# A language-model layer on eight cores: the first tile's feed-forward product moved behind the attention products, the last tile's centring moved to ScalarE

**Profiler page.** How to read it: one execution, slowest core, us unless ns; L and a number is a source line. 1 busy time by engine, 2 the same in 40 slices (tenths; PEclk the granted TensorE clock), 3 DMA queues, 4 the chain that set the end, 5 groups by cost and what they waited for, 6 DMA issues and landing times.

```text
span 92.7 us, 1312 instructions; the slowest of 8 cores (89.6 to 92.7 us)
## 1 busy us (share of the span) xinstructions
PE 79.2 (85%) x452; PEld 64.2 (69%) x452; DVE 64.1 (69%) x116; ACT 43.4 (47%) x93; POOL 50.9 (55%) x75
## 2 busy tenths in 40 slices
PE   5959942999968999999999996999999999998420
PEld 5836622888837867887799986989999867862310
DVE  0170658358769968987999169978557737989990
ACT  4024040957795929666182201232259558547200
POOL 5038749523996878878800520069953603589900
PEclk9999999999999999999999999999999999999999
DMA  1989520899989200000000000000000000110036
GB/s 14 279 173 284 219 80 0 228 258 309 271 249 324 68 0 4 0 0 7 7 0 0 0 0 0 0 0 0 7 0 0 0 0 0 39 74 0 0 119 220
DMA packets 4214, 7.49 MB, mean 81 GB/s; under 512 B 944, under 2 KB 1968, under 8 KB 4208
## 3 DMA queue, kind: packets, MB, share of 16 engines
q1 hardware_dynamic: 3648, 6.63, 24.9%
q10 hardware_dynamic: 432, 0.52, 1.7%
q0 software_dynamic: 128, 0.26, 1.0%
HBM read 6.36 MB, written 1.05 MB: 80 GB/s over the span
## 4 chain that ended last, share of the span: by engine, by line
PE 36%; DMA 17%; DVE 15%; issue 12%; POOL 10%; ACT 6%; SPq 1%; DVEq 0%; POOLq 0%
DMA raw_vo<-in_wvo 9%; PE acc L638 6%; PE acc L728 6%; PE tr L777 5%; DMA idx<-in_x_idx 4%; DVE ex L1140 4%; POOL wvo_lo L335 4%; POOL xs L315 3%; PE acc L751 3%; DMA xs<-in_emb,idx 3%; PE tok L777 3%; PE acc L804 3%; PE acc L796 3%; PE acc L797 2%; ACT wvo_hi L445 2%
## 5 line engine op out<-in xcount | busy, mean ns | idle before, releaser
L335 POOL TENSOR_TENSOR wvo_lo<-raw_vo,wvo_hi 128x512 fp32r<-128x512 f32 x6 | 8.4, 1418 | 4.8 <-ACT wvo_hi L445 4.8
L445 ACT ACTIVATE wqk_hi<-acc 128x512 fp32r<-128x512 f32 x8 | 4.8, 598 | 13.2 <-PE acc L751 6.7
L638 PE MATMUL acc<-zt_hi,qk_hi 128*128 128x256 f32 x32 | 9.2, 287 | 0.0
L638 PE MATMUL acc<-zt_hi,qk_lo 128*128 128x256 f32 x32 | 9.0, 281 | 0.0
L638 PE MATMUL acc<-zt_lo,qk_hi 128*128 128x256 f32 x32 | 9.0, 281 | 0.0
L445 ACT ACTIVATE wqk_hi<-raw_qk 128x1024 fp32r<-128x1024 f32 (+1 forms) x4 | 3.8, 951 | 9.4 <-DMA raw_qk<-in_wqk 9.4
L315 POOL DMA_INDIRECT xs<-in_emb,idx x4 | 5.5, 1368 | 4.7 <-DMA idx<-in_x_idx 3.9
L375 POOL TENSOR_SCALAR raw_qk<-raw_qk 128x512 f32<-128x512 f32 x4 | 3.4, 840 | 6.9 <-issue 6.9
L500 ACT ACTIVATE zt<-tok,bet,gam 128x128 f32<-128x128 f32 x16 | 6.0, 459 | 2.4 <-PE tok L740 2.4
L915 DVE TENSOR_TENSOR wqk_lo<-acc,wqk_hi 128x512 fp32r<-128x512 f32 x8 | 5.3, 671 | 1.9 <-ACT wqk_hi L445 1.9
L751 PE MATMUL acc<-vo_hi,zt_hi 128*128 128x512 f32 x16 | 6.4, 399 | 0.0
(11 more groups left out here) (185 smaller groups left out, 248.5 us busy)
## 6 DMA issues: line engine op xcount, KB each, us to landing
raw_vo<-in_wvo SPq DMA_DIRECT2D x4, 512.0 KB, 9.5
raw_qk<-in_wqk SPq DMA_DIRECT2D x3, 512.0 KB, 5.9
raw_qk<-in_ffn_w SPq DMA_DIRECT2D x1, 1024.0 KB, 9.0
out<-raw_vo SPq DMA_DIRECT2D x3, 256.0 KB, 2.1
raw_qk<-in_wqk SPq DMA_DIRECT2D x1, 256.0 KB, 4.1
raw_qk<-in_wqk ACTq DMA_DIRECT2D x1, 256.0 KB, 4.3
pos_sb<-in_pos SPq DMA_DIRECT2D x1, 256.0 KB
fb_bc<-in_ffn_b SPq DMA_DIRECT2D x1, 256.0 KB, 9.2
```

Of the source, the lines that this page charges most:

```text
L335: pool.tensor_tensor(wvo_lo[:, c, a, :], raw_vo[:, c, a, :], wvo_hi[:, c, a, :].bitcast(F32), ALU.subtract).then_inc(wvo_lo_ready, 1)
L445: return act.activation(dst, src, ACT.Copy, **kw)
L638: ins = pe.matmul(out_ap, l, r, start=(n == 0), stop=(n == len(terms) - 1))
```

**Starting point.**

| | us |
|---|---|
| time before, median of 3 runs (range) | 99.83 (99.09 to 99.97) |
| the profiled execution's own time | 94.49 |
| its span on the slowest core | 92.7 |
| spans of the eight cores | 89.6 to 92.7 |
| PE, PE weight loads busy | 79.2, 64.2 |
| VectorE (DVE), ScalarE (ACT), GpSimd (POOL) busy | 64.1, 43.4, 50.9 |
| last attention product's passes end | 82.3 |
| last output addition on VectorE | 89.47 to 90.21 |

**Computes.**

```python
h = tok(x)                                   # embeddings, convolution, soft positions: [8, 512, 512]
h = h + attn(layernorm(h))
h = h + ffn(layernorm(h))

def attn(x):                                 # residual = x
    x_norm = normalise(x) * gamma + beta
    q, k, v = x_norm @ qkv                   # 512 columns each
    scores = where(causal, q @ k.T * scale, -inf)
    return softmax(scores) @ v @ o_proj + x

def ffn(x):                                  # int8 weights and rows
    x_scale = maximum(max(abs(x), axis=2) / 127, 1e-12)
    x_q = clip(round(x / x_scale), -128, 127)
    acc = x_q @ w_q.T                        # w_q: rounded weight, w_scale: per output column
    return acc * x_scale * w_scale + bias
```

**Change tried.** The feed-forward product of tile 0 is issued behind the last attention product instead of between two of them, and the three keep-warm products are gone. Its dequantisation on VectorE and its output addition on GpSimd move behind it. The centring of the last tile is issued on ScalarE instead of VectorE, ahead of the quantised copy of tile 2, which changes places with the scaling of tile 1.

```diff
@@ GpSimd @@
             ffn_rstd(0)
             add_bias(1)
             ffn_rstd(1)
-            add_out(0)
             ffn_rstd(2)
             add_bias(2)
             add_bias(3)
+            add_out(0)
             dequantise_second()
             ffn_rstd(3)
             add_out(1)
@@ ScalarE, centre(n) @@
                 i = LATE[n]
                 act.wait_ge(h2_ready, n + 1)
+                if i == LAST:
+                    act.wait_ge(y_ready, NT - 1)
                 act.activation(y[:, i, :], h2[:, i, :], ACT.Identity, bias=hsum[:, i:i + 1], scale=-float(T))\
                    .then_inc(y_ready, 1)
@@ ScalarE @@
             square_sum(2)
             round_row(2)
+            centre(3)
+            qt_quantised(2, NT)
             scale_second()
-            qt_quantised(2, NT)
             square_sum(3)
             qt_quantised(3, NT // 2)
@@ TensorE @@
-            def keep_warm(count):
-
-                for _ in range(count):
-                    pe.matmul(s_bank[LATE[0]][:, :], q_t[:, 0, cols(LATE[0])], w_t[:, 0, :], start=True, stop=True)
@@ TensorE @@
             scores(3)
             p_t(2)
-            feed_forward(0)
             attend_hi(2, range(2))
             p_t(3)
             attend_hi(2, range(2, 3))
             q_transposes(1)
             attend_lo(2)
             attend(3)
+            feed_forward(0)
+            rounded_transposes(2)
             feed_forward(1)
-            rounded_transposes(2)
-            keep_warm(3)
             feed_forward(2)
             rounded_transposes(3)
             feed_forward_last()
@@ VectorE, centre(n) @@
-                if n == 2:
-                    dve.wait_ge(y_ready, 2)
+                dve.wait_ge(y_ready, 2)
@@ VectorE @@
             row_reciprocal(3)
             dequant_scale(0)
-            dequantise(0)
             pt_lo_part(3)
             residual_sum(2)
             centre(2)
@@ VectorE @@
             dequant_scale(1)
             residual_sum(3)
-            centre(3)
+            dequantise(0)
             dequant_scale(2)
             quant_max(3)
             quant_scale(3)
```

**Forecast.** PE sets the pace until the last attention product ends at 82.3 us, then the last tile's chain through VectorE and GpSimd. Terms +1.3 and -0.1 sum to +1.2 us on 99.83 us: 101.0 us, range 100.0 to 101.9.

**Outcome.** The kernel now needs 1.5% more time.

| | before | changed |
|---|---|---|
| median of 10 runs (range), us | 95.72 (95.05 to 99.97) | 98.59 (96.32 to 101.01) |
| the profiled execution's own time | 94.49 | 95.52 |
| its span on the slowest core | 92.7 | 93.7 |
| last residual sum starts on VectorE | 82.36 | 82.16 |
| last output addition ends on VectorE | 90.21 | 91.19 |

The changed kernel is slower: the ratio to the kernel before is 1.015, with a 95% interval of 1.008 to 1.022. Both kernels have executions at 95.0 to 97.3 us (six of ten before, five changed) and executions at 99.0 to 101.1 us (in these some cores of the changed kernel show a mean granted clock near 0.84), and the ratio compares executions of the former kind alone, while the medians in the table are of all ten.

What follows compares the result with a forecast made beforehand.

Steps and rivals of the forecast that it cites:

- The base: Time of the kernel before, 99.83 us, on which the forecast of 101.0 us stands.
- The GpSimd term: On GpSimd, the moved first-tile addition (about 1.27 us) delays the last variance power from 86.98 to near 88.3 us.
- The way from there to the end: VectorE takes the last scale before the third tile's addition, which ends near 90.0 instead of 88.75 us; +1.3 us.
- The rounding: VectorE's last-tile rounding starts near 85.2 instead of 84.79 us, yet ends near 86.3 us again, behind GpSimd's addition.
- The centring: Last tile's centring leaves VectorE (0.50 us) for ScalarE (about 0.72 us); the later rounding start is mostly hidden.
- The PE term: Taking the first tile's feed-forward product from between PE's attention products gains 0.1 us, as it filled a gap.
- a way to a faster kernel: PE's 1.03 us gained whole, VectorE's rounding and third addition 1.0 and 0.6 us less: 98.5 us; faster 0.06.

**Why the direction was right and the time was wrong.**

The main cause of the loss is the place of the first tile's output addition in GpSimd's list. It had run in idle time; now it stands between the last bias addition and the second tile's dequantisation, and all that GpSimd does behind it ends later. Among this is the variance power, the power of -1/2 that GpSimd takes of the last tile's variance and that VectorE needs for the last scale. Moved alone in the kernel before, it puts the end of the last output addition back from 7.85 to 9.19 us, counted from the start of the last residual sum on VectorE, and gives a ratio of 1.017 (1.010 to 1.025); the whole change gives 9.01 us and 1.015 (1.008 to 1.022).

**The base, wrong.** The prediction put its +1.2 us on 99.83 us, the median of three runs, and said 101.0 us, with 100.0 as the lowest. Over ten runs the median of the kernel before is 95.72 us, and that of the changed kernel 98.59. The step that failed is this choice, not the difference: the three runs, 99.09 to 99.97 us, lay at the upper end of the ten (95.05 to 99.97), and the profiled execution's own time of 94.49 us stood in the same table, 5 us below them. The sum on the median of 95.72 us would have been 96.9 us. That too is 1.7 us from the median of 98.59 us, which is no value near which runs lie: five of the changed kernel's ten runs gave 96.32 to 97.31 us, the other five 99.88 to 101.01 us, and no run shows that the change moved any from one part to the other. The difference is measured by the ratio, with 1.4 us. The range of 1.9 us allowed for an error in the difference, and for none in the base, which was the larger one.

**The GpSimd term, right.** It was forecast that the addition of 1.27 us, put ahead of the variance steps, moves the variance power by 1.3 us, and the end with it. With that part alone the power ended 1.35 us later (4.62 to 5.97) and the last output addition 1.34 us later. Two small terms that the forecast didn't have are in this: the second tile's dequantisation on GpSimd, now beside the rounding on VectorE, took 1.45 us instead of 1.27, and the first variance step 0.19 instead of 0.25.

**The way from there to the end, right.** It was forecast that VectorE takes the last scale in order ahead of the third tile's addition, which then meets GpSimd's own addition and ends 0.55 us behind it. The trace has the wait of 0.90 us for GpSimd's power. The third tile's addition takes 1.61 us instead of 1.25, because it starts nearer to the start of GpSimd's addition; in all five kernels with this order, the one before among them, it ends 1.77 to 1.78 us behind the power. With the last scale put behind that addition in the changed kernel, the last output addition ended at 8.10 instead of 9.01 us, and the ratio to the kernel before was 1.005 (0.998 to 1.011).

**The rounding, nearly right.** It was forecast to start 0.4 us later and yet end at about the same time, since it ends 0.28 us behind GpSimd's operation in either kernel. It started 0.32 us later (2.44 to 2.76) and ended 0.18 us earlier (3.93 to 3.75). In the changed kernel it ran from 84.93 to 85.93 us and so ended 0.29 us behind GpSimd's operation, which ended at 85.64 us; GpSimd was earlier there because of the centring, of which the next point tells. None of that sets the end any more: the power ends 2.0 us behind the rounding.

**The centring, a gain that was missed.** The prediction saw in it only a price on ScalarE (0.72 against 0.50 us) that is hidden. With the centring back on VectorE the end was 0.18 us later: GpSimd's two bias additions, which it overlaps, took 2.68 us together instead of 2.51, and since the change GpSimd's list is the path. This explains why the whole change (9.01 us) loses less than the addition moved alone (9.19 us).

**The PE term, too large.** It was put at 0.1 us and is 0.0: the attention product waits for ScalarE's eviction and starts 0.59 us behind the eviction's start in both kernels, and with the first tile's feed-forward product put back in PE's gap the end was 9.01 us as without it.

Together, by the traces: +1.34 from GpSimd's order, -0.18 from the centring, 0.00 from PE, which is +1.16 us; forecast was +1.2, of +1.3 and -0.1. That the sums agree so closely is in part luck: the 0.1 us put on PE is not there, and the 0.18 us of the centring, put at nothing, stands in its place. The ratio of 1.015 is 1.4 us on 95.72 (0.7 to 2.1 by its interval).

The prediction also worked out a way to a faster kernel, at 98.5 us: PE's 1.03 us gained whole, and VectorE's rounding and third addition clear of GpSimd's operations. The measured median of 98.59 us is next to that number by chance. PE gained nothing, the rounding still took 1.00 us and the third addition 1.61 us beside GpSimd, and the number, too, stood on the base of 99.83 us.

**What to carry to other kernels.**

An operation that runs in an engine's idle time is free only there. Before it is moved within an in-order list, add its duration to each later entry of that list and look for the one that another engine takes next; here the variance, two short steps on one column, carried the cost to the end, and not the moved addition's own result. Where such a late value is needed, put it behind the work that doesn't need it: here that exchange took back 0.91 of 1.16 us.

Before a difference is put on a base, hold the few times at hand against the profiled execution's own time. If they lie 5 us apart in a kernel of 95 us, the base isn't known better than that, and the range has to hold both ends, however sure the difference is.

**What the runs showed of the hardware.**

In these traces VectorE and GpSimd hold each other up where both work in SBUF, and the one whose operation started first was not slowed. VectorE's rounding takes 512 columns from SBUF to SBUF, as the centring does in 0.50 us. It took 1.50 us when it started 0.05 us behind the start of GpSimd's operation, 1.09 us at 0.46 us behind, 1.00 us at 0.56 us and 0.84 us at 0.71 us, and it always ended 0.28 to 0.29 us behind GpSimd's operation. The other way round, GpSimd's step on one column took 0.61 instead of 0.19 us when VectorE's addition had started 0.12 us ahead of it, and the second tile's dequantisation on GpSimd, started while the rounding ran, took 1.45 instead of 1.27 us. VectorE's dequantisations, which read one operand from PSUM, kept their 0.74 to 0.75 us beside GpSimd. The Trainium skill has this in "SBUF — State Buffer", section "Who interferes with whom": a VectorE instruction in a two-port mode contends with GpSimd, one with two inputs in SBUF contends with a GpSimd instruction that reads SBUF, and "Issue order, not op shape, decides who blocks." The traces here agree with it, with the numbers above, down to a step of 0.19 us on a single column.

Two GpSimd operations in a row still leave VectorE a way in between them. The centring, issued on VectorE some 0.2 us before the first of two bias additions ended, took its 0.50 us, and the second addition, which began in that time, took 1.45 instead of 1.28 us.

PE's granted clock was 1.00, its level of 2.4 GHz, in each of the stretches from 60 to 90 us of the changed kernel, with a PE gap of 0.63 us in them and without any keep-warm products.
